# A decoder layer with 32 experts: the experts' stage joined to the main block, 13 weight places instead of 8, and a new placement of the main block's work

**Profile.** The page is one execution under the profiler, slowest core; times in us unless marked ns, Lnnn a source line. Parts: engine busy times, 40 slices in busy tenths (PEclk is TensorE's granted clock), DMA queues, the critical chain, the costliest instruction groups (busy, mean ns, idle before and its releaser), DMA issues. The chain is left out here.

```text
span 1115.8 us, 11670 instructions
## 1 busy us (share of the span) xinstructions
PE 872.8 (78%) x3258; PEld 486.4 (44%) x3258; DVE 806.1 (72%) x1481; ACT 443.1 (40%) x757; POOL 554.0 (50%) x514
## 2 busy tenths in 40 slices
PE   4585897558888786767989868879689698888892
PEld 1143644345554343544444446644354244334341
DVE  5389978999999979999699999999842132222231
ACT  2674448435653347554345653633120121111120
POOL 5486437644554667992168893636605011221232
PEclk8676666857899887975699976999879898999997
DMA  6540000000001113000011300011285298989943
GB/s 241 191 179 8 19 1 20 19 1 1 0 19 39 39 51 128 31 20 0 1 45 56 126 1 1 1 38 40 78 361 193 68 343 272 299 271 302 304 84 47
DMA packets 35709, 109.86 MB, mean 98 GB/s; under 512 B 7200, under 2 KB 7904, under 8 KB 31552
## 3 DMA queue, kind: packets, MB, share of 16 engines
q1 hardware_dynamic: 25920, 97.79, 23.9%
q0 software_dynamic: 9728, 11.37, 5.5%
HBM read 84.67 MB, written 38.80 MB: 111 GB/s over the span
## 5 line engine op out<-in xcount | busy, mean ns | idle before, releaser
L771 POOL TENSOR_TENSOR ex_w<-ex_w 128x512 f32<-128x512 f32 x256 | 332.1, 1314 | 213.2 <-DVE ex_w L1283 192.8
L1283 DVE TENSOR_TENSOR_SCAN ex_w<-bank,ex_w 128x512 f32<-128x512 f32 x256 | 303.8, 1212 | 6.6 <-ACT bank L970 2.3
L970 ACT ACTIVATE bank<-ex_w,a_neg 128x512 f32<-128x512 f32 x256 | 175.8, 690 | 218.6 <-DVE ex_w L1283 217.3
L1494 PE MATMUL bank<-cf,ex_w 128*128 128x128 f32 x1024 | 184.1, 313 | 3.5 <-DVE ex_w L1292 3.5
L1485 PE MATMUL bank<-bc_parts,cb 96*128 96x512 bf16 x256 | 114.8, 451 | 90.9 <-DVE ex_w L1292 90.8
L1494 PEld LDWEIGHTS bank<-cf,ex_w 128*128 128x128 f32 x1024 | 153.2, 165 | 48.2 <-issue 28.0
L1292 DVE TENSOR_TENSOR ex_w<-ex_w,bank 128x512 f32<-128x512 f32 x256 | 164.6, 675 | 9.1 <-PE bank L1494 8.8
L1710 POOL DMA_INDIRECT out<-ex_out,ex_token x32 | 49.4, 1542 | 199.9 <-DVE ex_token L1683 176.7
L1461 PE MATMUL bank<-xT,shw 128*128 128x512 f32 x256 | 128.6, 637 | 1.6 <-ACT xT L895 0.8
L1607 PE MATMUL ex_bank<-ex_w,ex_rowsT 128*128 128x512 f32 x256 | 125.8, 616 | 1.5 <-ACT ex_rowsT L1649 1.5
L1683 DVE CAST ex_token<-ex_rows 128x1 uint32<-128x1 f32 x32 | 4.9, 152 | 125.7 <-DMA out<-ex_out,ex_token 125.7
(11 more groups left out here) (173 smaller groups left out, 1188.9 us busy)
## 6 DMA issues: line engine op xcount, KB each, us to landing
ex_w<-expert_w SPq DMA_DIRECT2D x32, 1536.0 KB, 8.0
shw<-shared_w SPq DMA_DIRECT2D x24, 512.0 KB, 3.9
rows_dram<-rowx SPq DMA_DIRECT2D x1, 8448.0 KB, 25.1
ex_rows<-rows_dram SPq DMA_DIRECT2D x32, 264.0 KB, 3.2
base<-x_in SPq DMA_DIRECT2D x4, 1024.0 KB, 6.4
xr<-x_in SPq DMA_DIRECT2D x16, 256.0 KB, 2.9
out<-base SPq DMA_DIRECT2D x16, 256.0 KB, 2.2
xr<-ctx_t SPq DMA_DIRECT2D x4, 512.0 KB, 4.0
```

Of the source, the lines that this page charges most:

```text
L771: nc.gpsimd.tensor_tensor(scan_in[:, k % N_DBU, :], dtu[:, c, :], b_all[:, n, :], ALU.mult).then_inc(S["scan_in"], 1)
L970: nc.scalar.activation(decay_ps[k % N_DA][:, :], dt_of(b, c), ACT.Exp, scale=a_neg[:, c, n:n + 1]).then_inc(S["decay"], 1)
L1283: V.tensor_tensor_scan(state[:, k % N_H, :], decay_ps[k % N_DA][:, :], scan_in[:, k % N_DBU, :], 0.0, ALU.mult, ALU.add).then_inc(S["scan" ...
L1494: ins = MM(y_ps[:, t * P:(t + 1) * P], src[:, t * P:(t + 1) * P], ident, start=first and t == 0, stop=last and t == TT - 1, is_transpose=True)
```

**Starting point.**

| | before |
|---|---|
| median of 3 (us) | 1117.86 (1116.53 to 1125.58) |
| profiled execution, time and span (us) | 1118.33, 1115.8 |
| PE, DVE busy | 872.8 (78%), 806.1 (72%) |
| ACT, POOL busy | 443.1 (40%), 554.0 (50%) |
| granted TensorE clock, mean | 0.826 |
| memory traffic | 109.86 MB, mean 98 GB/s |
| chain that ended last: the adds `out<-ex_out` | 17% |

**Reference program.**

```python
# x: 4 * 512 tokens seen as 2048 rows; E = 32, K = 4, H = 512, F = 256, FS = 512
# the attention and the scan come first, each added to x
topk_idx, topk_w = _gate(x, gate_w, gate_bias)          # 4 of 32 experts for each token
buf = jnp.zeros((E, CAP, H), x.dtype).at[flat_e, slot].set(x_rep, mode='drop')   # CAP = 128 rows
h = jax.nn.silu(jnp.einsum('ech,ehf->ecf', buf, w1)) * jnp.einsum('ech,ehf->ecf', buf, w3)
ob = jnp.einsum('ecf,efh->ech', h, w2)
y = ob[flat_e, jnp.minimum(slot, CAP - 1)]
y = jnp.where(keep[:, None], y, 0.0)
out = (y.reshape(n, K, H) * topk_w[:, :, None]).sum(1)
shared = jax.nn.silu(x @ shared_gate) * (x @ shared_up) @ shared_down
x = x + out + shared
```

**Modification.**

- The experts' stage is no second block. Its instructions stand at the end of each engine's list in the main block, written out for all 32 experts rather than in a loop over the ring. The barrier between the blocks goes, and with it a second load of the identity and the expert numbers.
- The ring has 13 places (`N_W`). Places 0 to 7 are the scan's work space as before; 8 and 9 take over buffers of the gated stage, 10 and 11 those of the shared part, 12 those of the routing, which had memory of their own. The experts' own tiles lie over other buffers of the main block (`late`, `base`), and its banks are the main block's.
- Six experts are loaded early, four more in `early_rest` (before: two), three in `late`, which waits for the last down product of the shared part. The rest, 19, are loaded each when a place comes free.
- The first four loads of expert rows are a task of the placement (`rows`).
- The schedule is the best of more placements: besides the ones from the plain durations, it starts from ones with durations stretched by random factors of 0.85 to 1.15, drawn six times, and judges by the later end of `rows` and `ffn_down` instead of that of `scatter`.

```diff
+N_W, N_R, N_X, N_O = 13, 4, 2, 4
+N_EARLY, N_GATED, N_FFN = 6, 10, 12
+F2 = 2 * FE
+WCOLS = KD * F2 + FE // P * D
...
-           "early_rest": 1.0},
+           "early_rest": 2.0, "rows": 0.5, "late": 1.5},
...
-         "early": 0.0, "early_rest": 0.0}
+         "early": 0.0, "early_rest": 0.0, "rows": 3.0, "late": 0.0}
...
-JUSTIFIED = 6
+JUSTIFIED, ROUNDS = 8, 6
...
+        "rows": [("scatter", B - 1, TT * TOPK - 1), ("ln2_T", B - 1, TT - 1)],
+        "late": [("ffn_down", B - 1, TT - 1), ("rows", B - 1, N_R - 1)],
...
+STRETCH = {}
...
-    return COST[ENGINE[job[0]]][job[0]]
+    return COST[ENGINE[job[0]]][job[0]] * STRETCH.get(job[0], 1.0)
...
-    best = trial = place(after, then, None)
-    for _ in range(JUSTIFIED):
-        ended = {j: e - LANDS.get(j[0], 0.0) for j, e in trial[3].items()}
-        trial = place(after, then, latest_starts(after, then, ended))
-        if trial is None:
-            break
-        best = min(best, trial, key=lambda s: s[3][("scatter", B - 1, TT * TOPK - 1)])
-    return best
+    def ended_in(trial):
+        return max((trial[3][("rows", B - 1, 0)], trial[3][("ffn_down", B - 1, TT - 1)]))
+    def justified(trial, passes):
+        tried = [trial]
+        while trial and len(tried) <= passes:
+            ended = {j: e - LANDS.get(j[0], 0.0) for j, e in trial[3].items()}
+            trial = place(after, then, latest_starts(after, then, ended))
+            tried.append(trial)
+        return [t for t in tried if t]
+    found = justified(place(after, then, None), JUSTIFIED)
+    draw = np.random.default_rng(1)
+    for _ in range(ROUNDS):
+        for task in ENGINE:
+            STRETCH[task] = draw.uniform(0.85, 1.15)
+        ranks = [latest_starts(after, then, {j: e - LANDS.get(j[0], 0.0) for j, e in t[3].items()})
+                 for t in justified(place(after, then, None), 3)]
+        STRETCH.clear()
+        for rank in ranks:
+            found += justified(place(after, then, rank), 2)
+    return min(found, key=ended_in)
...
+        late = stack.enter_context(nc.sbuf_tensor("late", [P, 9 * T + T + 2 * P + 3], F32))
...
+            scan_part = ex_flat[:, 0:8 * WCOLS]
+            gated_part = ex_flat[:, 8 * WCOLS:N_GATED * WCOLS]
+            ffn_part = ex_flat[:, N_GATED * WCOLS:N_FFN * WCOLS]
+            rows_part = ex_flat[:, N_FFN * WCOLS:N_W * WCOLS]
...
-            inw = sb("inw", [P, DCTX // P, DI])
+            inw = gated_sb(DCTX // P, DI)
...
-            shw = sb("shw", [P, 2, 2, KD * P])
+            shw = ffn_sb(2, 2, KD * P)
...
-            rowx = sb("rowx", [P, TT, ROW])
+            rowx = rows_sb(TT, ROW)
...
-            gx = sb("gx", [P, CH, T])
+            gx = gated_sb(CH, T)
...
-            turn_b = sb("turn_b", [P, 4, T])
+            turn_b = gated_sb(4, T)
...
-            turn_c = sb("turn_c", [P, 4, T])
+            turn_c = ffn_sb(4, T)
...
+            rows = late[:, 0:N_R * ROW].rearrange("p (r w) -> p r w", w=ROW)
+            e_at = N_R * ROW
+            rowsT = late[:, e_at:e_at + N_X * D].rearrange("p (x d) -> p x d", d=D)
+            th, sl, h, hT_e = (late[:, e_at + N_X * (D + i * FE):e_at + N_X * (D + (i + 1) * FE)].rearrange("p (x f) -> p x f", f=FE)
+                               for i in range(4))
+            ob = base[:, 0, :, :]
+            w4 = sb("ex_w4", [P, N_X, TOPK])
+            wt = sb("ex_weight", [P, N_X])
+            tok = sb("ex_token", [P, N_R], U32)
+            hid_ps, turn_ps, ht_ps, down_ps = banks[0:2], banks[2:4], banks[4:6], banks[6:8]
...
-                    for e in range(N_EARLY, N_W):
+                    for e in range(N_EARLY, N_GATED):
                         load_expert(sp, e, e)
 
-                tasks = dict(ctx=load_ctx, tile=load_tile, shared=load_shared, down=load_down, store=store, batch=load_batch,
+                def load_rows(b, e):
+                    if e == 0:
+                        sp.wait_ge(scattered, 16 * TT * TOPK * B)
+                    if e >= N_R:
+                        sp.wait_ge(down_done, e - N_R + 1)
+                        sp.wait_ge(ids, e - N_R + 1)
+                    sp.dma_start(rows[:, e % N_R, :], rows_dram[bass.ts(e, CAP), :]).then_inc(r_in[e % N_R], 16)
+                def late_experts(b, i):
+                    sp.wait_ge(*done("ffn_down", B - 1, TT - 1))
+                    for e in range(N_GATED, N_W):
+                        load_expert(sp, e, e)
+                tasks = dict(rows=load_rows, late=late_experts, ctx=load_ctx, tile=load_tile, shared=load_shared, down=load_down, store=store, batch=load_batch,
                              blank=blank, early=early, early_rest=early_rest)
                 for task, b, i in ORDER["sp"]:
                     tasks[task](b, i)
+                for e in range(N_R, E):
+                    load_rows(B, e)
+                    if e - N_R + N_W < E:
+                        load_expert(sp, e - N_R + N_W, (e - N_R) % N_W)
...
+                pool.wait_ge(stored, 16 * TT * B)
+                for e in range(E):
+                    pool.wait_ge(down_copy, e + 1)
+                    pool.wait_ge(ids, e + 1)
+                    if e:
+                        pool.wait_ge(added, 16 * e)
+                    nc.gpsimd.indirect_dma_start(
+                        out=out, out_offset=bass.IndirectOffsetOnAxis(ap=tok[:, e % N_R:e % N_R + 1], axis=0),
+                        in_=ob[:, e % N_O, :], in_offset=None, bounds_check=B * T + P - 1,
+                        compute_op=ALU.add).then_inc(added, 16)
+                pool.wait_ge(added, 16 * E)
...
+                def copy_rows(e):
+                    act.wait_ge(turned, e + 1)
+                    if e >= N_X:
+                        act.wait_ge(hidden, e - N_X + 1)
+                    nc.scalar.copy(rowsT[:, e % N_X, :], turn_ps[e % N_X][:, :]).then_inc(turned_copy, 1)
+                copy_rows(0)
+                for e in range(E):
+                    act.wait_ge(hidden, e + 1)
+                    if e >= N_X:
+                        act.wait_ge(silu_done, e - N_X + 1)
+                    nc.scalar.activation(th[:, e % N_X, :], hid_ps[e % N_X][:, 0:FE], ACT.Tanh, scale=0.5).then_inc(tanh_done, 1)
+                    if e + 1 < E:
+                        copy_rows(e + 1)
+                    act.wait_ge(h_turned, e + 1)
+                    if e >= N_X:
+                        act.wait_ge(down_done, e - N_X + 1)
+                    nc.scalar.copy(hT_e[:, e % N_X, :], ht_ps[e % N_X][:, 0:FE]).then_inc(h_turned_copy, 1)
...
+                def copy_out(e):
+                    dve.wait_ge(down_done, e + 1)
+                    if e == 0:
+                        dve.wait_ge(stored, 16 * TT * (B - 1))
+                    if e >= N_O:
+                        dve.wait_ge(added, 16 * (e - N_O + 1))
+                    V.tensor_copy(ob[:, e % N_O, :], down_ps[e % N_X][:, :]).then_inc(down_copy, 1)
+                for e in range(E):
+                    x_, r_ = e % N_X, e % N_R
+                    dve.wait_ge(r_in[r_], 16 * (e // N_R + 1))
+                    if e >= N_X:
+                        dve.wait_ge(h_done, e - N_X + 1)
+                    V.scalar_tensor_tensor(w4[:, x_, :], rows[:, r_, E_AT:E_AT + TOPK], iota_e[:, e:e + 1],
+                                           rows[:, r_, W_AT:W_AT + TOPK], ALU.is_equal, ALU.mult).then_inc(picked, 1)
+                    dve.wait_ge(picked, e + 1)
+                    V.tensor_reduce(wt[:, x_:x_ + 1], w4[:, x_, :], AX_X, ALU.add).then_inc(w_done, 1)
+                    if e >= N_R:
+                        dve.wait_ge(added, 16 * (e - N_R + 1))
+                    V.tensor_copy(tok[:, r_:r_ + 1], rows[:, r_, ID_AT:ID_AT + 1]).then_inc(ids, 1)
+                    dve.wait_ge(tanh_done, e + 1)
+                    V.scalar_tensor_tensor(sl[:, x_, :], th[:, x_, :], 1.0, hid_ps[x_][:, 0:FE], ALU.add, ALU.mult).then_inc(silu_done, 1)
+                    dve.wait_ge(silu_done, e + 1)
+                    if e >= N_X:
+                        dve.wait_ge(h_turned, e - N_X + 1)
+                    V.scalar_tensor_tensor(h[:, x_, :], sl[:, x_, :], wt[:, x_:x_ + 1], hid_ps[x_][:, FE:F2], ALU.mult, ALU.mult).then_inc(h_done, 1)
+                    if e:
+                        copy_out(e - 1)
+                copy_out(E - 1)
...
-        expert_block(nc, stack, ex_w, w_in, load_expert, const_f, out, rows_dram)
...
-N_W, N_R, N_X, N_O = 8, 4, 2, 4
-N_EARLY, AHEAD_W = 6, 4
...
+                def rows_in(e):
+                    pe.wait_ge(r_in[e % N_R], 16 * (e // N_R + 1))
+                    if e >= N_X:
+                        pe.wait_ge(turned_copy, e - N_X + 1)
+                    for k in range(KD):
+                        last = nc.tensor.transpose(turn_ps[e % N_X][:, k * P:(k + 1) * P], rows[:, e % N_R, k * P:(k + 1) * P], ident)
+                    last.then_inc(turned, 1)
+                def gate_and_up(e, half):
+                    if half == 0:
```

(196 more changed lines are left out.)

26 lines of the change are left out of this document (14 added, 12 removed).

**After the run.** The kernel now needs 0.76% more time.

| | before | after |
|---|---|---|
| median (us) | 1120.17, 8 runs (1116.53 to 1125.58) | 1130.62, 8 runs (1126.68 to 1135.74) |
| profiled execution, time and span (us) | 1118.33, 1115.8 | 1134.20, 1132.3 |
| PE, DVE busy (us) | 872.8, 806.1 | 875.0, 809.0 |
| granted clock, mean | 0.826 | 0.830 |
| memory traffic (MB) | 109.86 | 109.82 |

Time after over time before is 1.0076 (95% interval 1.0046 to 1.0106): the change made the kernel 10 us slower. Work, clock and traffic are the same; what differs is where the engines wait.

The account below looks back on a forecast made before the run. The prediction took memory traffic, not arithmetic, to bound the last 250 us, where the change acts. Savings of 11.4 (ring), 5 (passage) and 2 us (main block), about 18 us, gave 1100 us, range 1083 to 1114.

Parts of the forecast that it names:

- Main block: New instruction order until about 867 us: VectorE, busy nine tenths, leaves little to gain; 2 us saved, 7 either way.
- The ring of 13 places: Experts' adds: 19 instead of 24 experts loaded in step; five move from 7.63 to 5.36 us, 11.4 us saved.
- The passage between the blocks: Last shared addition to first add: rows asked for earlier, barrier gone, about 9 us possible, 5 counted after queue delays.
- The other side: Main block 10 us longer, seven loads delay rows and stores as much; ends at 1128 us; slower by over 1%: 0.06.
- The loads' traffic bounds the experts' stage: Last 250 us: memory traffic, not arithmetic, is the bound; an expert costs 2.27 us more while 1.5 MB loads compete.

**Why the prediction was wrong.**

The forecast was 1100 us, with a range of 1083 to 1114; measured were 1130.6, ratio 1.0076 (1.0046 to 1.0106). A time within 1% of the old one had been given a chance of 0.20. The main cause: in the new order of SyncE's one DMA queue the six early expert loads, 9.4 MB, go out 6 us ahead of the shared part's weights for the last batch (at 798.7 and 804.9 us); before, they went out 1.3 us behind them. The shared weights land 23.6 us after they were asked for, TensorE idles 20.3 us for them, and routing, scatter and experts all follow late: the first add to the output comes at 908.1 instead of 892.3 us. Two runs show it. With the early loads moved back behind the shared weights and nothing else, the changed kernel took 1113.7 us, ratio 0.9925 to the kernel before. With the early loads moved ahead of them in the kernel before, and nothing else, that took 1145.3 us instead of 1122.9, with the same wait (19.9 us). Of the 28 us between the forecast gain of 18 and the measured loss of 10 this order is some 17 (ratio 1.0076 against 0.9925); the rest is in the ring and the passage below.

- *Main block, 2 us saved with 7 either way, since VectorE is nine tenths busy.* This is the step that failed. The reasoning held for the scan part: the last scan starts at 792.3 us, before at 792.6. It does not hold behind the scan, where VectorE's busy share falls to 3 or 4 tenths and single transfers set the time. The nine tenths were read too far: the page before has VectorE at 8, 4 and 2 tenths in the three slices from 781 to 865 us, so the last 75 us or so of the main block had another limit. There the new placement swapped two requests. From the request for the shared weights to the first add it took 14.4 us longer than before (103.1 against 88.7), and 17.0 longer than the same kernel with the order put back (86.1). The durations in the change could have warned: the placement gives the early loads 3.0 us of SyncE and a landing of 0.0, so their 9.4 MB do not exist for what is asked for behind them. The kernel before has the same two figures; nothing in them kept its order the good one. The trace before had the other half: while they land, from 804 to 828 us, the DMA engines are busy 0.98 at 396 GB/s, some 24 us in which anything urgent that is asked for waits.
- *The ring of 13 places, 11.4 us saved.* The forecast moved five experts from 7.63 to 5.36 us a step. The trace gives 1.8 us (216.0 to 214.2 from first to last add), and a whole ring of 8 in the changed kernel with the shared weights first took 1112.7 us against 1113.7 with 13. Two errors. First, 5.36 us is no pace that an expert can keep: it is the rate at which the adds catch up on a TensorE that has run ahead. Before the change TensorE's last product ends at 1095.9 us, 12 us before the last add, and an add that lands in 4.4 us can follow the one before after 5.3. With the loads to freed places left out, each expert took 5.80 us, all of it TensorE, and after the change the 14 last steps took 5.68 each. From 7.63 to 5.80 five experts would give 9.2 us, and between the adds 13 places do save 9.3 against 8 (210.4 and 219.7). Second, the bytes are only moved, and no engine was waiting for weights: from the first add on TensorE waits for no expert's weights in any of the profiled kernels, and what is late is the adds, which land more slowly beside the loads (5.5 us in the median with the shared weights first and 13 places, 4.7 without the loads). A load that goes out before the experts delays the last scatter, the rows and the stores by what it saves behind: with 8 places the first add came 75.7 us after the request for the shared weights and the adds took 219.7; with 13 it was 86.1 and 210.4.
- *The passage between the blocks, 5 of 9 us saved.* The 9 us are there: in the changed kernel with the shared weights first, with 8 places or with all seven later loads put last, the passage from the request for the shared weights to the first add is 13 us shorter than before (75.7 and 75.5 against 88.7). How much of this is the removed barrier and how much the new order and layout, no run parts. With the later loads where the change has them, and only the early ones moved back, 2.6 us are left (86.1). As changed, the last scatter takes 13.8 us to land and the last store 13.9, beside or behind expert loads, and the first add waits for both. That they share a queue with rows and stores was foreseen; the price was set at 4 us and is 10 (13 less 2.6).
- *The other side: placement 10 us worse and the seven loads as much again.* Near in direction, wrong in place. The seven loads alone do not make the kernel slower than before: with them in place and only the six early ones moved back it is 0.75% faster.
- *The loads' traffic bounds the experts' stage.* Right, and shown: without the 19 loads to freed places, whose experts then use wrong weights, the kernel with the shared weights first took 1081.1 us (ratio 0.9638) and its stage 179.8 us instead of 210.4. The floor is close below: 179.8 us is TensorE's own work, 5.80 us an expert.

In the Trainium skill, the page DMA: Bandwidth & Descriptors says under Queues, rings and completion order that each DMA engine takes up the descriptors of one ring in ring order. The trace agrees: a 0.5 MB load that otherwise lands in 3.9 us took 23.6 us behind 9.4 MB of the same queue.

The end after the last add is 2.6 us longer than before (10.1 against 7.5), and in all runs of the joined kernel that were profiled; no run tells why. Whether the shared weights would land sooner from another engine's queue was not tried; the scatter, which comes from GpSimd's queue, was slowed by the expert loads as well (13.8 us).

**What to carry to other kernels.**

A prefetch that is free for the engines is not free for the queue: before a placement is trusted, look for what is asked for behind every large load, and give the load its landing time in the model. Before a ring gets more places, look whether any engine waits for what it holds. Where it is only the traffic that slows a stage, loading further ahead pays only if there is idle DMA time in which nothing else is waited for; otherwise it moves the wait to whatever lands just before. A pace read behind a backlog is a rate of catching up; take the stage's floor from the slowest engine's work per step.

**What the runs showed of the hardware.**

- The loads of expert weights take all of the DMA engines: 0.99 busy at 403 GB/s for 24 us, 9.7 MB by product, while TensorE is busy 3.42 us (the shares by stretch of the kernel after, columns as above):

```profile
804.00:828.00 24.00, 3.42 (x19) 1.72 (x17) 0.69 (x1) 4.85 (x8) 0.20 (x1) 0.68 0.99 403
```

- The adds are dear for their bytes. With no weight loads beside them the DMA engines were busy 0.53 at only 93 GB/s, rows included, and one add took 4.7 us to land in the median (5.0 at most); beside loads up to 11.5 us.
- An indirect DMA that GpSimd issues is not spared: the last scatter landed after 13.8 us beside four expert loads of SyncE's queue, where the median scatter of the kernel takes 2.4 us; with the six early loads put back behind the shared weights it was 10.5 us, again beside four.
